# A 32-expert feed-forward step on one core: up products two steps in front of the down product

## The chip, the cores and the metric

The kernel runs on one core of a Trainium2 chip. The metric is the device time of one execution in microseconds. The kernel before took 3093.23 us, the median of three runs (3091.45 to 3097.17).

## The reference, cut to what matters

The program is a chain of six residual blocks on 2048 tokens of width 256: two 8-expert feed-forward steps, a state-space step, an attention step, and, twice, the 32-expert step that the change is about:

```python
scores = sigmoid(x @ gate_w)                       # 2048 x 32
topk_w, topk_i = top_k(scores, 6); topk_w /= sum(topk_w)
combine = one_hot(topk_i) weighted by topk_w        # 2048 x 32
g = einsum('td,edf->tef', x, wg)                    # 32 experts, d = 256, f = 96
u = einsum('td,edf->tef', x, wu)
act = silu(g) * u
routed = einsum('tef,efd,te->td', act, wd, combine)
out = routed + silu(x @ sg) * (x @ su) @ sd         # shared expert, f = 192
x = x + 0.5 * out
```

All 32 experts are computed for every token, and the weight of an expert that a token did not choose is 0.

## The kernel before, in words

Each of the two 32-expert steps (`ffn1`) is a row of stages with a barrier between them. The trace names them f4 and f6: `n` is the norm and the router, `m` the shared expert, and `x` the 32 experts (f4x and f6x). The change is in the class `FFN`, which does both the shared expert and the 32 experts.

The experts are taken in groups of four, which makes 384 hidden rows, three chunks of 128. There are eight groups, taken two at a time (the slots 0 and 1 of a round), so an x stage has four rounds. A round is a loop body of 24 steps: for each slot, for each of four blocks b of 512 tokens, for each of three chunks c. A stage has 96 steps. Every product is made of three passes over a high and a low part of both factors (`product`, L76), so one step is, on TensorE (PE):

- up: 6 matmuls of 512 columns into a PSUM bank G, and 6 into a bank U;
- down: 12 matmuls of 256 columns into `O`, two banks that gather the three chunks of a block.

Between them stands a chain over the other engines, with the steps numbered n and two buffers of each kind, taken in turn:

- ScalarE (ACT): `silu` of G (L597), then the high part `h_hi` of h (L600);
- VectorE (DVE): U times silu, in place (L688), then times the routing weights of this step (`lanes`), giving h (L692), then the low part `h_lo` = h - `h_hi` (L699); at a chunk with c = 0, behind `h_lo`, the read-out of the block before, `x += 0.5 * O`, in two halves (L668);
- GpSimd (POOL): `prepare` splits the next slot's weights into high and low parts, six instructions (L555, L558), once the slot's last down product of the round before is done;
- SyncE (SP): loads the lanes tile of step n + 6 once h of step n is written (L444), and the raw weights (L1232, L1235).

The order of PE is written out by hand: one up product ahead of the loop, then `up(i, n + 1)`, `down(i, n)`. The last round is written out behind the loop. The loop of DVE has its last read-out at the end of its body:

```python
                if c == 0 and n:
                    read_out(i, n - 1)
            read_out(i, N - 1)
```

`down` waits for `s_hlo` (L634 in front of its first matmul), and at c = 0 for `s_out`, which each half of a read-out raises by one: the first half before tile t = 0, the second before t = 2. `up` waits for `s_silu` and `s_h`, which give its banks free.

Of the kernel before, what the change touches and what calls it, by code (L numbers as in the profile page):

```python
# [493 lines left out]
class FFN(Part):  # L494
# [10 lines left out]
    def __init__(self, nc, M, s, tag, groups, NF, load, weight=None, lanes=None, loads=3):  # L505
        self.nc, self.M, self.groups, self.NF, self.load, self.weight, self.lanes = nc, M, groups, NF, load, weight, lanes
        self.beside = None
        self.NB = T // 512
        self.sizes = [min(P, NF - c) for c in range(0, NF, P)]
        self.NC = NC = len(self.sizes)  # L510
        self.two = two = 2 if groups > 1 else 1
        self.rounds = groups // two
        self.steps = [(slot, b, c) for slot in range(two) for b in range(self.NB) for c in range(NC)]
        self.N = len(self.steps)
        self.LOADED = loads * 16
        self.NW = len(self.full(0))

        def sb(name, shape, dt=F32):
            return s.sb(tag + name, shape, dt)

        self.raw = [[sb(f"raw_{w}{j}", [P, 2, NF]) for w in "gu"] + [sb(f"raw_d{j}", [P, NC, D])] for j in range(two)]
        self.wts = [[[sb(f"{w}_{q}{j}", [P, 2, NF], F32R) for q in ("hi", "lo")] for w in "gu"]
                    + [[sb(f"d_{q}{j}", [P, NC, D], F32R) for q in ("hi", "lo")]] for j in range(two)]
        self.sg = [sb(f"silu{j}", [P, 512]) for j in range(2)]
        self.hf = [sb(f"h{j}", [P, 512]) for j in range(2)]
        self.hr = [[sb(f"h_{q}{j}", [P, 512], F32R) for q in ("hi", "lo")] for j in range(2)]
        self.s_raw = [s.sem(f"{tag}raw{j}") for j in range(two)]
        (self.s_whi, self.s_wlo, self.s_g, self.s_u, self.s_silu) = (
            s.sem(tag + n) for n in ("w_hi", "w_lo", "g", "u", "silu"))
        (self.s_h, self.s_hhi, self.s_hlo, self.s_down, self.s_out, self.s_mul) = (  # L530
            s.sem(tag + n) for n in ("h", "h_hi", "h_lo", "down", "out", "mul"))

    def take_psum(self, s):
        self.psG = [s.ps(f"G{j}") for j in range(2)]
        self.psU = [s.ps(f"U{j}") for j in range(2)]
        self.psO = s.ps("O", (P, 1024))

    def full(self, slot):
# [22 lines left out]
    def sync(self, sp):  # L561
        raw, NW, two, rounds, load, N, lanes = self.raw, self.NW, self.two, self.rounds, self.load, self.N, self.lanes
        if rounds == 1:
            return
        with sp.Fori(0, rounds - 1) as i:
            for n in range(N):
                sp.wait_ge(self.s_h, i * N + (n + 3))
                lanes.load(sp, self, i, n + lanes.RING)
                if n % (N // two) == 2:
                    j = n // (N // two)  # L570
                    sp.wait_ge(self.s_wlo, i * (NW * two) + NW * (j + 1))
                    load(sp, raw[j], i * two + (two + j), self.s_raw[j])
        for n in range(N - lanes.RING):
            sp.wait_ge(self.s_h, (rounds - 1) * N + (n + 3))
            lanes.load(sp, self, rounds - 1, n + lanes.RING)

    def gpsimd(self, pool):
# [8 lines left out]

    def scalar(self, act):
        nc, sg, hf, hr, psG, N = self.nc, self.sg, self.hf, self.hr, self.psG, self.N
        rounds, steps, sizes = self.rounds, self.steps, self.sizes
        act.sem_inc(self.s_silu, 2)  # L590
        act.sem_inc(self.s_hhi, 2)
        with act.Fori(0, rounds) as i:
            for n, (slot, b, c) in enumerate(steps):
                k, j = sizes[c], n % 2
                act.wait_ge(self.s_g, i * N + (n + 1))
                act.wait_ge(self.s_h, i * N + (n + 1))
                nc.scalar.activation(sg[j][0:k, :], psG[j][0:k, :], ACT.Silu).then_inc(self.s_silu, 1)  # L597
                act.wait_ge(self.s_h, i * N + (n + 3))
                act.wait_ge(self.s_down, i * N + (n + N - 1))  # L599
                nc.scalar.activation(hr[j][0][0:k, :], hf[j][0:k, :], ACT.Copy).then_inc(self.s_hhi, 1)  # L600
                if self.beside:
                    self.beside.scalar_beside(act, n)

    def tensor(self, pe):
# [6 lines left out]
        def up(i, n):  # L611

            slot, b, c = steps[n % N]
            k, j = sizes[c], n % 2
# [12 lines left out]
        def down(i, n):  # L627
            slot, b, c = steps[n]
            k, j = sizes[c], n % 2
# [12 lines left out]
        up(0, 0)  # L642
        if rounds > 1:
            with pe.Fori(0, rounds - 1) as i:
                for n in range(N):
                    up(i, n + 1)
                    down(i, n)
        for n in range(N):
            if n + 1 < N:
                up(rounds - 1, n + 1)  # L650
            down(rounds - 1, n)
            if self.beside:
                self.beside.tensor_beside(pe, n)
# [1 line left out]
    def vector(self, dve):  # L655
        nc, sg, hf, hr, psU, psO, N = self.nc, self.sg, self.hf, self.hr, self.psU, self.psO, self.N
        two, rounds, steps, sizes, groups, weight = self.two, self.rounds, self.steps, self.sizes, self.groups, self.weight
        lanes = self.lanes
        x = self.M["x"]

        def read_out(i, n):
# [14 lines left out]
                if t % 2:  # L676
                    last.then_inc(self.s_out, 1)

        dve.sem_inc(self.s_h, 2)
        dve.sem_inc(self.s_out, 2)  # L680
        with dve.Fori(0, rounds) as i:  # L681
            for n, (slot, b, c) in enumerate(steps):
                k, j = sizes[c], n % 2
                dve.wait_ge(self.s_u, i * N + (n + 1))
                dve.wait_ge(self.s_silu, i * N + (n + 3))  # L685
                dve.wait_ge(self.s_hhi, i * N + (n + 1))  # L686
                if lanes:
                    nc.vector.tensor_tensor(sg[j][0:k, :], psU[j][0:k, :], sg[j][0:k, :], ALU.mult)\  # L688
                        .then_inc(self.s_mul, 1)
                    dve.wait_ge(self.s_mul, i * N + (n + 1))  # L690
                    dve.wait_ge(lanes.s_tile[n % lanes.RING], lanes.full(self, i, n))  # L691
                    nc.vector.tensor_tensor(hf[j][0:k, :], lanes.tiles[n % lanes.RING][0:k, :], sg[j][0:k, :], ALU.mult)\  # L692
                        .then_inc(self.s_h, 1)
                else:
                    nc.vector.tensor_tensor(hf[j][0:k, :], psU[j][0:k, :], sg[j][0:k, :], ALU.mult)\
                        .then_inc(self.s_h, 1)
                dve.wait_ge(self.s_hhi, i * N + (n + 3))
                dve.wait_ge(self.s_down, i * N + (n + N - 1))  # L698
                nc.vector.tensor_tensor(hr[j][1][0:k, :], hf[j][0:k, :], hr[j][0][0:k, :], ALU.subtract)\  # L699
                    .then_inc(self.s_hlo, 1)  # L700
                if self.beside:
                    self.beside.vector_beside(dve, n)
                if c == 0 and n:
                    read_out(i, n - 1)
            read_out(i, N - 1)


class FirstWeights(Part):
# [515 lines left out]
def ffn1(nc, M, name, gate, wg, wu, wd, sg, su, sd, y_rows=None):  # L1224
# [19 lines left out]
    with Stage(nc, name) as s:  # L1244
        lanes = Lanes(nc, s, E, F, PER)
        experts = FFN(nc, M, s, "e_", E // PER, PER * F, load, lanes=lanes, loads=5)
        with Stage(nc, name + "s") as s2:
# [1245 lines left out]
```

## Time and profile before

| | us |
|---|---|
| median of three runs | 3093.23 |
| the profiled execution | 3091.86 |
| its span | 3090.2 |
| stage f4x, first matmul to start of the last | 1646.9 to 2076.0 |
| stage f6x, first matmul to start of the last | 2652.1 to 3079.5 |

The profile is of one execution; its rows give a start in us from the start of the span, a duration in us, the engine, the line in the file, the tiles written and read, and in square brackets how long the engine had been idle before, and which instruction ended that. Durations of matmuls overlap, since they are pipelined: how fast PE goes is read from the distance between two starts. The granted clock is the share of full speed that TensorE was given in a stretch: 1.00 is 2.4 GHz, 0.50 is 1.2 GHz, and values between are a mix of the two levels.

### The profile page before, as it was taken

What the parts mean: (1) busy time and instruction counts of PE and PEld (TensorE: products, weight loads), DVE (VectorE), ACT (ScalarE), POOL (GpSimd) and SP (SyncE); (2) the same over time, 40 slices, a digit from 0 to 9 for tenths busy, and PEclk for the clock granted to TensorE, in tenths of its full rate; (3) what the DMA queues carried; (4) which work ended last, traced back from release to release, by engine and by line L of the source; (5) the groups of instructions that cost most, each with busy time, mean ns of one, the idle gap of its engine ahead of it and who ended that gap; (6) DMA issues with size and microseconds to landing.
All of it is one profiled execution on the core that took longest, in us unless ns stands there. A gap on an engine that the chain in (4) does not pass through costs nothing. (4 is left out here: it accounts for less than half of the span.)

```text
span 3090.2 us, 47344 instructions
## 1 busy us (share of the span) xinstructions
PE 2771.6 (90%) x14144; PEld 1966.4 (64%) x14144; DVE 2015.3 (65%) x3579; ACT 1358.8 (44%) x3256; POOL 1388.6 (45%) x1434
## 2 busy tenths in 40 slices
PE   5997499999999999499958999988999996899998
PEld 2664267677677776266537888875455544788887
DVE  5322689989899999522264666565888875466655
ACT  2221355556566565222132222225988893222222
POOL 1332277677577767233231212104888883121210
PEclk8998699999999999599979999998999997999999
DMA  6112200000000000511132222210000001232222
GB/s 230 42 45 62 48 14 1 15 14 11 5 14 14 7 9 1 199 39 42 32 94 74 82 85 71 76 51 1 1 1 0 0 0 39 75 85 83 70 76 62
DMA packets 143857, 144.48 MB, mean 47 GB/s; under 512 B 64765, under 2 KB 106270, under 8 KB 143590
## 3 DMA queue, kind: packets, MB, share of 16 engines
q1 hardware_dynamic: 131942, 119.17, 13.1%
q0 software_dynamic: 7488, 18.63, 1.9%
q10 hardware_dynamic: 4224, 4.19, 0.4%
q8 instruction: 100, 1.64, 0.2%
q14 instruction: 103, 0.84, 0.1%
HBM read 126.72 MB, written 17.05 MB: 47 GB/s over the span
## 5 line engine op out<-in xcount | busy, mean ns | idle before, releaser
L1492 POOL TENSOR_TENSOR atm_probs_lo<-atm_probs,atm_probs_hi 128x512 fp32r<-128x512 f32 x256 | 329.4, 1311 | 72.6 <-ACT atm_probs_hi L1612 72.5
L600 ACT ACTIVATE f_e_h_hi<-f_e_h 128x512 fp32r<-128x512 f32 x192 | 121.4, 632 | 508.5 <-DVE f_e_h L692 508.5
L555 POOL TENSOR_TENSOR f_e_g_hi<-f_e_raw_g,zero 128x768 fp32r<-128x768 f32 x16 | 23.5, 1467 | 600.3 <-PE f4x_O L76 257.9
L2122 POOL TENSOR_TENSOR ssmm_mix<-ssmm_decay,ssmm_cb 128x512 f32<-128x512 f32 x128 | 189.2, 1478 | 191.1 <-DVE ssmm_decay L2383 177.8
L699 DVE TENSOR_TENSOR f_e_h_lo<-f_e_h,f_e_h_hi 128x512 fp32r<-128x512 f32 x192 | 151.4, 788 | 161.9 <-ACT f_e_h_hi L600 158.4
L2360 DVE SCALAR_TENSOR_TENSOR ssmm_conv<-ssmm_padded,ssm_conv_w_x,ssmm_conv 128x512 f32<-128x512 f32 x198 | 213.1, 1076 | 48.9 <-ACT ssmm_conv L2292 46.6
L1659 DVE TENSOR_REDUCE atm_row_max<-atm_S 128x1 f32<-128x512 f32 x256 | 168.3, 677 | 16.1 <-PE atm_S L1533 15.8
L1611 ACT ACTIVATE atm_probs<-atm_T 128x512 f32<-128x512 f32 x256 | 154.3, 603 | 41.5 <-PE atm_T L1552 40.4
L692 DVE TENSOR_TENSOR f_e_h<-f_lanes,f_e_silu 128x512 f32<-128x512 f32 x192 | 155.8, 812 | 9.5
L1612 ACT ACTIVATE atm_probs_hi<-atm_T 128x512 fp32r<-128x512 f32 x256 | 155.6, 608 | 0.0
L2383 DVE TENSOR_TENSOR_SCAN ssmm_decay<-ssmm_ps_decay,head_delta 128x512 f32<-128x512 f32 x128 | 154.9, 1210 | 0.0
L2229 PEld LDWEIGHTS ssmm_ps_y<-ssmm_xdt,ssmm_mix 128*128 128x128 f32 x1024 | 126.3, 194 | 32.5 <-issue 32.5
L2229 PE MATMUL ssmm_ps_y<-ssmm_xdt,ssmm_mix 128*128 128x64 f32 x1024 | 140.8, 281 | 0.0
L1552 PE MATMUL atm_T<-atm_q_shifted,atm_k_stack 64*128 64x512 f32 x256 | 127.4, 498 | 4.7 <-ACT atm_probs_hi L1612 4.5
L1533 PE MATMUL atm_S<-atm_k_stack,atm_q_stack 64*128 64x512 f32 x256 | 126.5, 497 | 2.0 <-DVE atm_row_max L1659 1.1
L2126 POOL TENSOR_TENSOR ssmm_xdt_decayed<-ssmm_xdt,ssmm_decay 128x256 f32<-128x256 f32 x128 | 126.4, 988 | 0.0
L76 PE MATMUL f4x_O<-f_e_d_hi,f_e_h_hi 128*128 128x256 f32 x384 | 111.6, 291 | 14.9 <-DVE f_e_h_lo L699 14.4
L76 PE MATMUL f6x_O<-f_e_d_hi,f_e_h_hi 128*128 128x256 f32 x384 | 111.2, 289 | 14.1 <-DVE f_e_h_lo L699 13.6
L688 DVE TENSOR_TENSOR f_e_silu<-f4x_U,f_e_silu 128x512 f32<-128x512 f32 x96 | 66.2, 690 | 86.7 <-PE f4x_U L76 86.6
L688 DVE TENSOR_TENSOR f_e_silu<-f6x_U,f_e_silu 128x512 f32<-128x512 f32 x96 | 66.2, 690 | 85.0 <-PE f6x_U L76 84.9
L2134 POOL TENSOR_TENSOR ssmm_y_sum<-ssmm_y,ssmm_x_skip 128x256 f32<-128x256 f32 x128 | 97.0, 758 | 50.6 <-DVE ssmm_y L2403 31.4
L2328 ACT ACTIVATE ssmm_x_skip<-ssmm_ps_x,ssm_d_skip 128x64 f32<-128x64 f32 x512 | 118.7, 314 | 0.2 <-issue 0.2
(661 smaller groups left out, 8785.4 us busy)
## 6 DMA issues: line engine op xcount, KB each, us to landing
f_lanes<-f_weight_rows SPq DMA_DIRECT2D x128, 192.0 KB, 2.8
f_lanes<-f_weight_rows SPq DMA_DIRECT2D x128, 128.0 KB, 2.9
f_w_g<-in_L_ffn_w_dram SPq DMA_DIRECT2D x16, 512.0 KB, 8.6
f_w_u<-in_L_ffn_w_dram SPq DMA_DIRECT2D x16, 512.0 KB, 9.2
f_w_d<-in_L_ffn_w_dram SPq DMA_DIRECT2D x16, 512.0 KB, 10.0
f_lanes<-f_weight_rows SPq DMA_DIRECT2D x128, 64.0 KB, 2.0
f_e_raw_g<-in_L_ffn_wg_dram SPq DMA_DIRECT2D x32, 192.0 KB, 3.2
f_e_raw_u<-in_L_ffn_wu_dram SPq DMA_DIRECT2D x32, 192.0 KB, 3.7
```

Source lines behind the costliest of these rows:

```text
L76: last = nc.tensor.matmul(out, lhs[a], rhs[b], start=start and n == 0, stop=stop and n == len(PASSES) - 1, **kw)
L688: nc.vector.tensor_tensor(sg[j][0:k, :], psU[j][0:k, :], sg[j][0:k, :], ALU.mult)\
L692: nc.vector.tensor_tensor(hf[j][0:k, :], lanes.tiles[n % lanes.RING][0:k, :], sg[j][0:k, :], ALU.mult)\
L699: nc.vector.tensor_tensor(hr[j][1][0:k, :], hf[j][0:k, :], hr[j][0][0:k, :], ALU.subtract)\
L1492: nc.gpsimd.tensor_tensor(pr[j][1][:, :], pT[j][:, :], pr[j][0][:, :], ALU.subtract)\
L1611: nc.scalar.activation(pT[j][:, :], psT[u % 2][:, :], ACT.Exp, scale=HD ** -0.5)
L1612: nc.scalar.activation(pr[j][0][:, :], psT[u % 2][:, :], ACT.Exp, scale=HD ** -0.5).then_inc(s_exp, 1)
L1659: nc.vector.tensor_reduce(mx[n % 2][:, at:at + 1], psS[u % 2][:, :], AX, ALU.max).then_inc(s_mx, 1)
L2122: nc.gpsimd.tensor_tensor(mt[j][:, :, :], lt[j][:, :, :], cb[j][:, :].unsqueeze(1).to_broadcast([P, HG, P]), ALU.mult)\
L2229: last = nc.tensor.matmul(psY[:, h * PD:(h + 1) * PD], mt[j][:, h, :], xdt[j][:, h, :], start=True, stop=True)
L2360: nc.vector.scalar_tensor_tensor(acc[j][0:m, :], xr[j][0:m, t:t + L], w[:, col, t], acc[j][0:m, :], ALU.mult, ALU.add).then_inc(s_cv if k ...
L2383: nc.vector.tensor_tensor_scan(lt[j][:, :, :].rearrange("p h i -> p (h i)"), psA[:, :], delta[:, :], 0.0, ALU.mult, ALU.add).then_inc(s_sc ...
```

## The change

With lanes (the 32 experts) there are now R = 3 buffers of each kind, and 3 + 3 + 2 PSUM banks; the shared expert keeps R = 2. PE runs R - 1 = 2 up products ahead of a down product. DVE multiplies the routing weights into the silu first, and U into that, waiting for U only in front of the second. The read-out of a block comes one step later, at c = R - 2 = 1; that of the last block of a round is taken inside the next round, so the first round is written out and the loop holds the other three. The buffers for silu and h are taken in the stage that uses them. The core of the diff:

```diff
+        self.R = 3 if lanes else 2
...
-                sp.wait_ge(self.s_h, i * N + (n + 3))
+                sp.wait_ge(self.s_h, i * N + (n + self.R + 1))
...
-        act.sem_inc(self.s_silu, 2)
-        act.sem_inc(self.s_hhi, 2)
+        act.sem_inc(self.s_silu, R)
+        act.sem_inc(self.s_hhi, R)
...
-                act.wait_ge(self.s_h, i * N + (n + 3))
-                act.wait_ge(self.s_down, i * N + (n + N - 1))
+                act.wait_ge(self.s_h, i * N + (n + R + 1))
+                act.wait_ge(self.s_down, i * N + (n + N - R + 1))
...
-        up(0, 0)
+        ahead = self.R - 1
+        for n in range(ahead):
+            up(0, n)
         if rounds > 1:
             with pe.Fori(0, rounds - 1) as i:
                 for n in range(N):
-                    up(i, n + 1)
+                    up(i, n + ahead)
                     down(i, n)
         for n in range(N):
-            if n + 1 < N:
-                up(rounds - 1, n + 1)
+            if n + ahead < N:
+                up(rounds - 1, n + ahead)
             down(rounds - 1, n)
...
-        with dve.Fori(0, rounds) as i:
+        def whole(i, first):
             for n, (slot, b, c) in enumerate(steps):
-                k, j = sizes[c], n % 2
-                dve.wait_ge(self.s_u, i * N + (n + 1))
-                dve.wait_ge(self.s_silu, i * N + (n + 3))
+                k, j = sizes[c], n % self.R
+                dve.wait_ge(self.s_silu, i * N + (n + R + 1))
                 dve.wait_ge(self.s_hhi, i * N + (n + 1))
                 if lanes:
-                    nc.vector.tensor_tensor(sg[j][0:k, :], psU[j][0:k, :], sg[j][0:k, :], ALU.mult)\
+                    dve.wait_ge(lanes.s_tile[n % lanes.RING], lanes.full(self, i, n))
+                    nc.vector.tensor_tensor(sg[j][0:k, :], lanes.tiles[n % lanes.RING][0:k, :], sg[j][0:k, :], ALU.mult)\
                         .then_inc(self.s_mul, 1)
                     dve.wait_ge(self.s_mul, i * N + (n + 1))
-                    dve.wait_ge(lanes.s_tile[n % lanes.RING], lanes.full(self, i, n))
-                    nc.vector.tensor_tensor(hf[j][0:k, :], lanes.tiles[n % lanes.RING][0:k, :], sg[j][0:k, :], ALU.mult)\
-                        .then_inc(self.s_h, 1)
-                else:
-                    nc.vector.tensor_tensor(hf[j][0:k, :], psU[j][0:k, :], sg[j][0:k, :], ALU.mult)\
-                        .then_inc(self.s_h, 1)
-                dve.wait_ge(self.s_hhi, i * N + (n + 3))
-                dve.wait_ge(self.s_down, i * N + (n + N - 1))
+                dve.wait_ge(self.s_u, i * N + (n + 1))
+                nc.vector.tensor_tensor(hf[j][0:k, :], psU[j][0:k, :], sg[j][0:k, :], ALU.mult)\
+                    .then_inc(self.s_h, 1)
+                dve.wait_ge(self.s_hhi, i * N + (n + R + 1))
+                dve.wait_ge(self.s_down, i * N + (n + N - R + 1))
...
-                if c == 0 and n:
-                    read_out(i, n - 1)
-            read_out(i, N - 1)
+                if c == R - 2 and n >= (R - 1 if first else 0):
+                    read_out(i, n - R + 1)
+
+        whole(0, True)
+        if rounds > 1:
+            with dve.Fori(1, rounds) as i:
+                whole(i, False)
+        read_out(rounds - 1, N - 1)
```

How the instructions stand now is seen at two places. The first is VectorE at the border between two rounds of f6x. Before, the end of the loop body; `silu`, `h`, `h_lo` are the buffers, `O` the down product's banks, and the names in brackets are semaphores' names by number, not by use:

```order
L688 TENSOR_TENSOR f6_e_silu1<-f6x_U1,f6_e_silu1 128x512 [waits f1n_stat,f1_const,f1_xn_rows]
L692 TENSOR_TENSOR f6_e_h1<-f6_lanes5,f6_e_silu1 128x512 [waits load_const16,f1n_shift]
L698 REGISTER_ALU [waits f1n_stat]
L699 TENSOR_TENSOR f6_e_h_lo1<-f6_e_h1,f6_e_h_hi1 128x512 [waits f1n_veps]
L664 REGISTER_ALU
L668 SCALAR_TENSOR_TENSOR x<-f6x_O,x 128x512 [waits f1n_veps]
L668 SCALAR_TENSOR_TENSOR x<-f6x_O,x 128x512
L681 REGISTER_ALU
L681 COMPARE_AND_BRANCH
```

Now, the second step (n = 1) of the loop body, which holds that read-out of the round before:

```order
L691 TENSOR_TENSOR f6x_silu1<-f6_lanes1,f6x_silu1 128x512 [waits in_x2,f1n_stat]
L695 TENSOR_TENSOR f6x_h1<-f6x_U1,f6x_silu1 128x512 [waits f1_xn_rows,f1n_shift]
L698 REGISTER_ALU [waits f1n_stat]
L699 TENSOR_TENSOR f6x_h_lo1<-f6x_h1,f6x_h_hi1 128x512 [waits f1n_veps]
L667 REGISTER_ALU
L671 SCALAR_TENSOR_TENSOR x<-f6x_O,x 128x512 [waits f1n_veps]
L671 SCALAR_TENSOR_TENSOR x<-f6x_O,x 128x512
```

The two halves of the read-out have moved from the end of a round to behind `h_lo` of step 1 of the next, and U is read by the second multiply instead of the first.

The second place is TensorE in front of its loop in f6x. Before, one up product (G0, U0) and then the loop, which begins with that of step 1:

```order
L76 MATMUL f6x_U0<-xT_hi1,f6_e_u_lo0 128x512
L644 UNCONDITIONAL_BRANCH
L644 ISA
L76 MATMUL f6x_G1<-xT_hi1,f6_e_g_hi0 128x512 [waits f1_const]
L76 MATMUL f6x_G1<-xT_lo1,f6_e_g_hi0 128x512
```

Now, two up products (the second is G1, U1), and the loop begins with that of step 2:

```order
L76 MATMUL f6x_U1<-xT_hi1,f6_e_u_lo0 128x512
L647 UNCONDITIONAL_BRANCH
L647 ISA
L76 MATMUL f6x_G2<-xT_hi1,f6_e_g_hi0 128x512 [waits f1_const]
L76 MATMUL f6x_G2<-xT_lo1,f6_e_g_hi0 128x512
```

From there on every down product has two up products of later steps ahead of it, where it had one.

## Rows read from the trace of the kernel before

**Rows 1.** The page's first part: busy time, share of the span, instructions
```profile
PE 2771.6 (90%) x14144; PEld 1966.4 (64%) x14144; DVE 2015.3 (65%) x3579; ACT 1358.8 (44%) x3256; POOL 1388.6 (45%) x1434
```
**Rows 2.** Windows: stretch, us, busy of PE PEld DVE ACT POOL, PEclk, DMA, GB/s
```profile
2652.50:2665.00 12.50, 10.40 (x40) 8.17 (x40) 5.37 (x6) 2.34 (x4) 9.38 (x6) 0.79 0.11 35
...
2690.00:2702.50 12.50, 12.50 (x74) 11.02 (x73) 7.43 (x11) 3.65 (x7) 0.00 (x0) 1.00 0.20 64
...
1646.90:1654.30 7.40, 7.39 (x24) 5.74 (x24) 2.24 (x2) 0.60 (x1) 7.40 (x5) 0.74 0.19 34
...
2767.40:2770.10 2.70, 2.70 (x12) 2.70 (x13) 2.06 (x2) 0.50 (x1) 2.70 (x2) 0.50 0.14 52
```
**Rows 3.** Waits of TensorE, f4x and f6x: us in total, times, longest
```profile
PE f4x_O L76 <- DVE f_e_h_lo L699: 14.4, 8, 2.9
...
PE f6x_O L76 <- DVE f_e_h_lo L699: 13.6, 8, 2.8
```
**Rows 4.** The tiles' first and last starts: G and O of f6x
```profile
L76 PE MATMUL f6x_G<-xT_hi,f_e_g_hi x192: 389/396/764, 2652.1 to 3072.8; 128*128 128x512 f32 x192
...
L76 PE MATMUL f6x_O<-f_e_d_hi,f_e_h_lo x384: 278/283/416, 2662.9 to 3079.5; 128*128 128x256 f32 x192
...
L76 PE MATMUL f4x_O<-f_e_d_hi,f_e_h_lo x384: 278/283/419, 1657.8 to 2076.0; 128*128 128x256 f32 x192
```
**Rows 5.** Timeline, TensorE: first G of f4x, and of two steps of f6x
```profile
1646.91 0.77 PE L76 MATMUL f4x_G<-xT_hi,f_e_g_hi 128*128 128x512 f32 x1 [9.42 <-ACTq L590]
...
2693.36 0.40 PE L76 MATMUL f6x_G<-xT_hi,f_e_g_hi 128*128 128x512 f32 x1
...
2697.53 0.40 PE L76 MATMUL f6x_G<-xT_hi,f_e_g_hi 128*128 128x512 f32 x1
```
**Rows 6.** Timeline of one undisturbed step of f6x: chain from U to h_lo
```profile
2696.10 0.28 PE L76 MATMUL f6x_O<-f_e_d_hi,f_e_h_hi 128*128 128x256 f32 x1
...
2696.46 0.69 DVE L688 TENSOR_TENSOR f_e_silu<-f6x_U,f_e_silu 128x512 f32<-128x512 f32 x1 [1.21 <-PE f6x_U L76]
...
2697.19 0.69 DVE L692 TENSOR_TENSOR f_e_h<-f_lanes,f_e_silu 128x512 f32<-128x512 f32 x1
...
2698.75 0.69 DVE L699 TENSOR_TENSOR f_e_h_lo<-f_e_h,f_e_h_hi 128x512 fp32r<-128x512 f32 x1 [0.87 <-ACT f_e_h_hi L600]
```
**Rows 7.** Timeline at the end of the first round of f6x
```profile
2761.91 1.29 DVE L668 SCALAR_TENSOR_TENSOR x<-f6x_O,x 128x512 f32<-128x512 f32 x2 [2.64 <-PE f6x_O L76]
...
2767.40 0.57 PE L76 MATMUL f6x_O<-f_e_d_hi,f_e_h_hi 128*128 128x256 f32 x1 [2.78 <-DVE f_e_h_lo L699]
```
**Rows 8.** Timeline at the change of slot in a round, f6x
```profile
2708.99 0.69 DVE L688 TENSOR_TENSOR f_e_silu<-f6x_U,f_e_silu 128x512 f32<-128x512 f32 x1 [1.21 <-PE f6x_U L76]
...
2710.41 1.47 POOL L555 TENSOR_TENSOR f_e_g_hi<-f_e_raw_g,zero 128x768 fp32r<-128x768 f32 x1 [48.53 <-PE f6x_O L76]
...
2711.37 1.06 DVE L699 TENSOR_TENSOR f_e_h_lo<-f_e_h,f_e_h_hi 128x512 fp32r<-128x512 f32 x1 [0.87 <-ACT f_e_h_hi L600]
2712.35 1.28 DVE L668 SCALAR_TENSOR_TENSOR x<-f6x_O,x 128x512 f32<-128x512 f32 x2
...
2716.51 1.48 DVE L699 TENSOR_TENSOR f_e_h_lo<-f_e_h,f_e_h_hi 128x512 fp32r<-128x512 f32 x1 [0.78 <-ACT f_e_h_hi L600]
...
2718.04 0.39 PE L76 MATMUL f6x_O<-f_e_d_hi,f_e_h_hi 128*128 128x256 f32 x1 [0.51 <-DVE f_e_h_lo L699]
```
**Rows 9.** Timeline at the start of f4x and at the end of f6x
```profile
1652.67 1.84 POOL L558 TENSOR_TENSOR f_e_u_lo<-f_e_raw_u,f_e_u_hi 128x768 fp32r<-128x768 f32 x1
...
1652.75 2.31 DVE L692 TENSOR_TENSOR f_e_h<-f_lanes,f_e_silu 128x512 f32<-128x512 f32 x1
...
1657.41 0.40 PE L76 MATMUL f4x_O<-f_e_d_hi,f_e_h_hi 128*128 128x256 f32 x1 [2.95 <-DVE f_e_h_lo L699]
...
3078.11 0.39 PE L76 MATMUL f6x_O<-f_e_d_hi,f_e_h_hi 128*128 128x256 f32 x1 [1.64 <-DVE f_e_h_lo L699]
```
**Rows 10.** DMA issues: engine, count, KB each, median us to landing
```profile
f_lanes<-f_weight_rows SPq DMA_DIRECT2D x128, 192.0 KB, 2.8
```

More of the change, by code:

```diff
@@ L523, in __init__ @@
                     + [[sb(f"d_{q}{j}", [P, NC, D], F32R) for q in ("hi", "lo")]] for j in range(two)]
-        self.sg = [sb(f"silu{j}", [P, 512]) for j in range(2)]
-        self.hf = [sb(f"h{j}", [P, 512]) for j in range(2)]
-        self.hr = [[sb(f"h_{q}{j}", [P, 512], F32R) for q in ("hi", "lo")] for j in range(2)]
         self.s_raw = [s.sem(f"{tag}raw{j}") for j in range(two)]
@@ L531, in __init__, with take_buffers @@
             s.sem(tag + n) for n in ("h", "h_hi", "h_lo", "down", "out", "mul"))
-    def take_psum(self, s):
-        self.psG = [s.ps(f"G{j}") for j in range(2)]
-        self.psU = [s.ps(f"U{j}") for j in range(2)]
+    def take_buffers(self, s):
+        self.sg = [s.sb(f"silu{j}", [P, 512]) for j in range(self.R)]
+        self.hf = [s.sb(f"h{j}", [P, 512]) for j in range(self.R)]
+        self.hr = [[s.sb(f"h_{q}{j}", [P, 512], F32R) for q in ("hi", "lo")] for j in range(self.R)]
+        self.psG = [s.ps(f"G{j}") for j in range(self.R)]
+        self.psU = [s.ps(f"U{j}") for j in range(self.R)]
         self.psO = s.ps("O", (P, 1024))
@@ L573, in sync @@
         for n in range(N - lanes.RING):
-            sp.wait_ge(self.s_h, (rounds - 1) * N + (n + 3))
+            sp.wait_ge(self.s_h, (rounds - 1) * N + (n + self.R + 1))
             lanes.load(sp, self, rounds - 1, n + lanes.RING)
@@ L588, in scalar @@
         nc, sg, hf, hr, psG, N = self.nc, self.sg, self.hf, self.hr, self.psG, self.N
-        rounds, steps, sizes = self.rounds, self.steps, self.sizes
-        act.sem_inc(self.s_silu, 2)
-        act.sem_inc(self.s_hhi, 2)
+        rounds, steps, sizes, R = self.rounds, self.steps, self.sizes, self.R
+        act.sem_inc(self.s_silu, R)
+        act.sem_inc(self.s_hhi, R)
         with act.Fori(0, rounds) as i:
             for n, (slot, b, c) in enumerate(steps):
-                k, j = sizes[c], n % 2
+                k, j = sizes[c], n % self.R
                 act.wait_ge(self.s_g, i * N + (n + 1))
@@ L613, in up @@
             slot, b, c = steps[n % N]
-            k, j = sizes[c], n % 2
+            k, j = sizes[c], n % self.R
             toks = slice(b * 512, (b + 1) * 512)
@@ L628, in down @@
             slot, b, c = steps[n]
-            k, j = sizes[c], n % 2
+            k, j = sizes[c], n % self.R
             pe.wait_ge(self.s_hlo, i * N + (n + 1))
@@ L657, in vector @@
         two, rounds, steps, sizes, groups, weight = self.two, self.rounds, self.steps, self.sizes, self.groups, self.weight
-        lanes = self.lanes
+        lanes, R = self.lanes, self.R
         x = self.M["x"]
@@ L677, in read_out @@
                     last.then_inc(self.s_out, 1)
-        dve.sem_inc(self.s_h, 2)
+        dve.sem_inc(self.s_h, R)
         dve.sem_inc(self.s_out, 2)
-        with dve.Fori(0, rounds) as i:
+        def whole(i, first):
             for n, (slot, b, c) in enumerate(steps):
-                k, j = sizes[c], n % 2
-                dve.wait_ge(self.s_u, i * N + (n + 1))
-                dve.wait_ge(self.s_silu, i * N + (n + 3))
+                k, j = sizes[c], n % self.R
+                dve.wait_ge(self.s_silu, i * N + (n + R + 1))
                 dve.wait_ge(self.s_hhi, i * N + (n + 1))
                 if lanes:
-                    nc.vector.tensor_tensor(sg[j][0:k, :], psU[j][0:k, :], sg[j][0:k, :], ALU.mult)\
+                    dve.wait_ge(lanes.s_tile[n % lanes.RING], lanes.full(self, i, n))
+                    nc.vector.tensor_tensor(sg[j][0:k, :], lanes.tiles[n % lanes.RING][0:k, :], sg[j][0:k, :], ALU.mult)\
                         .then_inc(self.s_mul, 1)
                     dve.wait_ge(self.s_mul, i * N + (n + 1))
-                    dve.wait_ge(lanes.s_tile[n % lanes.RING], lanes.full(self, i, n))
-                    nc.vector.tensor_tensor(hf[j][0:k, :], lanes.tiles[n % lanes.RING][0:k, :], sg[j][0:k, :], ALU.mult)\
-                        .then_inc(self.s_h, 1)
-                else:
-                    nc.vector.tensor_tensor(hf[j][0:k, :], psU[j][0:k, :], sg[j][0:k, :], ALU.mult)\
-                        .then_inc(self.s_h, 1)
-                dve.wait_ge(self.s_hhi, i * N + (n + 3))
-                dve.wait_ge(self.s_down, i * N + (n + N - 1))
+                dve.wait_ge(self.s_u, i * N + (n + 1))
[3 more added lines that the diff above has]
+                dve.wait_ge(self.s_down, i * N + (n + N - R + 1))
                 nc.vector.tensor_tensor(hr[j][1][0:k, :], hf[j][0:k, :], hr[j][0][0:k, :], ALU.subtract)\
@@ L1255, in ffn1 @@
             with Stage(nc, name + "m") as m:
-                shared.take_psum(m)
+                shared.take_buffers(m)
                 route = Route(nc, M, m, score, E, 6)
@@ L1260, in ffn1 @@
         with Stage(nc, name + "x") as m:
-            experts.take_psum(m)
+            experts.take_buffers(m)
             run_block(nc, experts)
```

## The prediction

> **What bounds the kernel now.** I began with the page's busy times: TensorE is at work in 90% of the span, VectorE in 65% [rows 1], so it is TensorE's pauses that a change of order can give back. The changed code with three buffers runs in two stages only, f4x and f6x. In the windows of such a stage the reader sees TensorE without a pause (12.50 of 12.50 us) at full clock, 1.00, while VectorE is busy 7.43 of 12.50 and ScalarE 3.65 [rows 2]: undisturbed steps are bound by the matmuls alone. One step takes 4.18 us, from the start of G at 2693.36 to the next at 2697.53 [rows 5], and the change leaves each of its 24 matmuls as it is. So a stage can't be shorter than 96 x 4.18 = 401.3 us. It takes more: f4x goes from 1646.9 to 2076.0 and 0.1 for its last matmul, 429.2 us [rows 4, 5]; f6x from 2652.1 to 3079.5, 427.5 us [rows 4]. That leaves 27.9 and 26.2 us that are not matmuls at full speed.
>
> The waits of TensorE say where about half of that is: eight waits for `h_lo` in each stage, 14.4 and 13.6 us [rows 3]. The timelines give their kinds. At the stage's start the first down product waits 2.95 us [rows 9], since only one up product covers the first chain. At a round's end DVE first waits for the last down product, reads it out for 1.29 us, and only then begins the chain of the next round's first step: TensorE stands for 2.78 us [rows 7], three times in a stage. At a change of slot POOL's `prepare` holds up DVE, and TensorE waits 0.51 us [rows 8], three times. At the stage's end the last down product waits 1.64 us [rows 9]. The remainder is clock: after the wait of 2.78 us the down product runs at a granted clock of 0.50, the lower level [rows 2].
>
> **What goes.** The slack of a down product is what TensorE has to do between U of its step and itself. Before: a down product and an up product, one step, 4.18 us. The chain behind U is, counted from the start of the down product that follows U: DVE begins 0.36 later, `h_lo` ends at 2698.75 + 0.69, which is 3.34 us after 2696.10 [rows 6]. That fits by 0.8 us and anything more breaks it. Now:
> - slack is two steps, 8.36 us;
> - the chain is shorter by the multiply with the weights, which goes in front of the wait for U: it needs only the silu and the lanes tile. From U on, h, `h_hi` and `h_lo` remain, so `h_lo` ends near 3.34 - 0.73 = 2.61 us (0.73 is 2697.19 - 2696.46, one multiply and its handoff [rows 6]). I price the moved multiply at nothing: it lies under U's six matmuls, and if that cover were gone it would cost 0.73 of a slack of over 5;
> - the read-out at a round's end no longer stands before the next round's first steps.
>
> So the waits for `h_lo` all go, with the half speed that follows them. What stays is the low clock at the start, from the pause at the barrier ahead: mean clock 0.74 over 7.40 us, 1.9 us lost, in f4x, and 0.79 over 12.5 us, 2.6, in f6x [rows 2]; and small hitches behind no release, for which I leave 0.2 each. Gain: 27.9 - 1.9 - 0.2 = 25.8 and 26.2 - 2.6 - 0.2 = 23.4, together **49.2 us**. Of this 14.4 + 13.6 = 28.0 are waits, 21.2 clock, handoffs and waits too short to be listed.
>
> The same number of instructions is issued on every queue. SP's wait for h has moved with R, so a lanes tile is still fetched when h of its step is written, six steps (25 us) before its use, against 2.8 us to land [rows 10]. POOL's `prepare` of the next slot starts as before and has to be done one step earlier, 46 instead of 50 us on: its six instructions, at 1.47 [rows 8] to 1.84 [rows 9] each and their waits for DVE, come to some 11.5 us, covered four times over. DVE's first round is written out, which adds code and no work. The shared expert keeps two buffers, and only the order of two waits is turned there: nothing. The end of each stage is as before, last down product, then read-out.
>
> **What the change adds: one wait.** The read-out of a block now comes behind `h_lo` one step on, and the next block's first down product needs its first half. From the start S of a block's last down product: `h_lo` of the step in hand ends at S + 2.61, the first half of the read-out (0.64, half of 1.28 [rows 8]) at 3.25, the handoff to TensorE (2716.51 + 1.48 to 2718.04 [rows 8]) takes 0.05 to 0.1. TensorE wants it at S + 4.18, the second half 0.7 later. Undisturbed blocks fit with 0.8 us over.
>
> Disturbed ones may not. `prepare` starts with the end of the last down product of a slot: DVE began that step at 2708.99, so S is 2708.63, and POOL starts at 2710.41, S + 1.78 [rows 8]. `h_lo` would start at S + 2.61 - 0.69 = S + 1.92, just behind it. The trace has a DVE multiply with two SBUF inputs that began 0.08 us behind a POOL instruction of 1.84: it took 2.31 and ended 0.55 after POOL's [rows 9]. By that row `h_lo` ends at 1.78 + 1.47 + 0.55 = 3.80, the half read-out at 4.44, and TensorE, with 0.1 of handoff, waits 0.36 to 0.4 us. POOL prepares six more slots per stage behind a last down product (three at a change of slot, three at a round's end): 12 x 0.38 = **4.6 us** given back. The other end is the `h_lo` that ran beside POOL's first instruction before, 1.06 us, or the 1.48 beside a later one [rows 8]: with 1.48 the half is there at 4.14, no wait, 0. I take 4.6, since the 2.31 is the row with the same order of starts, POOL just ahead.
>
> The Trainium skill (SBUF — State Buffer, "Who interferes with whom") has VectorE with two SBUF inputs and a GpSimd instruction that reads SBUF exclude each other for a whole instruction, and whoever starts first wins. By that rule the sum is 44.6; by the duration of 1.06, taken as it stands, 49.2. The 2.31 of [rows 9] speaks for the rule, and the read-outs at 1.28 for two, beside POOL [rows 8], agree with what it says of instructions with one SBUF input.
>
> **The sum.** 49.2 - 4.6 = 44.6 us. The profiled execution took 3091.86 us, which gives 3047.3; from the median of the runs, 3093.23, it would be 3048.6. I take 3048.
>
> **The rivals.**
> - *POOL's lock does not bite* (`h_lo` gets in first, or is through before POOL's next): no new wait, 3091.9 - 49.2 = 3042.7. For it: 0.14 us decide the order. Against: S + 1.78 is earlier than S + 1.92 in the rows. Chance 0.25.
> - *The clock falls nevertheless.* The waits go, but some pause at each round's end (the loop's jump, the read-out) still drops the clock. Then of 49.2 only 28.0 to 35 is gained: with the 4.6 off, near 3062. For it: the clock did fall after pauses [rows 2]; against: the pause ahead of the drop was one of 2.78 us [rows 7], and none so long is left. Chance 0.10.
> - *The read-out is late at every block.* It is behind a chain now, where before it came as soon as the down product was done. A stage has 31 blocks after its first, so 62 in all; d us late each cost 62 x d. With d = 0.3, near 3064. Chance 0.07. **Slower** it gets from 49.2/62 = 0.8 us late on, which means a half read-out 1.6 us later than I reckon, at S + 4.9: at d = 1 it is 3091.9 - 49.2 + 62 = 3104.7. For it: DVE's queue is strictly in order, and a wait of ScalarE or for a bank would add up in it. Against: 7.43 of 12.50 busy [rows 2]. Chance 0.03.
> - *The change does not do what it says*: a buffer count too low or a wait off by one keeps TensorE one step ahead. Then 3092. The instructions' order shows two up products ahead, so 0.02.
>
> **How the numbers follow.** The forecast has 0.53. The likeliest case is 3048, with the unlocked one at 3042.7 and 1.5 us for the phase of the clock at the stages' borders below it, so the low end is 3041; above, the clock case ends the range at 3062. Left out are the late read-outs, the slower one and no change, and a part of the clock case. A measurement of this kernel can tell some 0.2% (6 us) from no change; every case but two is faster by more: faster 0.95, the same 0.02, slower 0.03.
>
> **What would show it.** Right: the list of TensorE's waits in f4x and f6x has no `h_lo`; the starts of G stay 4.18 apart across a round's end; the granted clock is 1.00 from some 6 us into a stage to its end; each stage is 404 to 407 us from first to last matmul; at six blocks per stage O waits some 0.4 us for the read-out of x; `h_lo` there lasts about 1.9 us. Wrong: a wait for x at all blocks, a clock under 1 inside the stages, a wait for the weights (POOL) or for lanes, or a stage longer than 410 us.

## The result, and the profile after

The changed kernel takes 3055.72 us, the median of four runs (3053.44 to 3057.63), against 3092.44 before (3091.45 to 3097.17): a ratio of 0.9872, interval 0.9857 to 0.9887. That is 36.7 us less. The forecast was 3048 with a range of 3041 to 3062, so the time lies inside, and the gain is 8 us smaller than the 44.6 forecast. The profiled execution took 3055.75 us, its span 3054.0.

The same views as before, of the kernel after. First the busy times, to set beside [rows 1]:

```profile
PE 2763.7 (90%) x14144; PEld 1961.3 (64%) x14144; DVE 2027.5 (66%) x3579; ACT 1359.9 (45%) x3256; POOL 1391.6 (46%) x1434
```

The counts are the same to the instruction. DVE has 12 us more busy time with the same work, the first sign that something holds its instructions up.

TensorE's waits in f6x (us in total, times, longest), where [rows 3] had `h_lo` with 13.6 us in 8. The read-out's line, with 1.3 us in 6, is the same in f4x:

```profile
PE f6x_G L76 <- ACTq L591: 9.4, 1, 9.4
PE f6x_O L76 <- DVE x L671: 1.3, 6, 0.4
```

No wait for `h_lo` is left. The wait of 9.4 us is that at the barrier ahead of the stage, as before. The stage's length, from first and last starts of the tiles, against [rows 4]:

```profile
L76 PE MATMUL f6x_G<-xT_hi,f_e_g_hi x192: 389/396/767, 2635.2 to 3037.2; 128*128 128x512 f32 x192
...
L76 PE MATMUL f6x_O<-f_e_d_hi,f6x_h_lo x384: 278/283/288, 2646.3 to 3043.4; 128*128 128x256 f32 x192
```

With 0.1 us for the last matmul, f6x is now 408.3 us long (427.5 before) and f4x as well (429.2), 40.1 less in both together. The windows (busy us of PE, PEld, DVE, ACT, POOL, then the granted clock) of 400 us of f6x, before and after:

```profile
2670.00:3070.00 400.00, 389.67 (x2187) 339.01 (x2186) 242.54 (x335) 111.62 (x183) 69.05 (x36) 0.98 0.27 76
```

```profile
2640.00:3040.00 400.00, 398.42 (x2265) 347.92 (x2264) 260.21 (x348) 115.77 (x190) 75.28 (x39) 1.00 0.25 77
```

The first row is of the kernel before, the second of the one after: the mean clock over these 400 us is 1.00 in place of 0.98, and TensorE pauses for 1.6 us in 400.

Most of what is left between 408.3 us and the floor of 401.3 (e1, below, has 403.2 in f6x) is seen at places like a round's end, in the timeline of the kernel after (start, duration, engine and line, tiles, idle time before and its releaser):

```profile
2744.25 0.40 PE L76 MATMUL f6x_G<-xT_hi,f_e_g_hi 128*128 128x512 f32 x1
...
2744.50 1.47 POOL L556 TENSOR_TENSOR f_e_g_hi<-f_e_raw_g,zero 128x768 fp32r<-128x768 f32 x1 [38.61 <-PE f6x_O L76]
2744.73 1.78 DVE L699 TENSOR_TENSOR f6x_h_lo<-f6x_h,f6x_h_hi 128x512 fp32r<-128x512 f32 x1 [0.86 <-ACT f6x_h_hi L601]
...
2746.43 1.27 DVE L671 SCALAR_TENSOR_TENSOR x<-f6x_O,x 128x512 f32<-128x512 f32 x2
...
2748.70 0.40 PE L76 MATMUL f6x_G<-xT_hi,f_e_g_hi 128*128 128x512 f32 x1
...
2749.67 1.83 POOL L559 TENSOR_TENSOR f_e_g_lo<-f_e_raw_g,f_e_g_hi 128x768 fp32r<-128x768 f32 x1
2749.89 2.17 DVE L699 TENSOR_TENSOR f6x_h_lo<-f6x_h,f6x_h_hi 128x512 fp32r<-128x512 f32 x1 [0.78 <-ACT f6x_h_hi L601]
...
2751.47 2.29 POOL L559 TENSOR_TENSOR f_e_u_lo<-f_e_raw_u,f_e_u_hi 128x768 fp32r<-128x768 f32 x1
2751.98 2.33 DVE L691 TENSOR_TENSOR f6x_silu<-f_lanes,f6x_silu 128x512 f32<-128x512 f32 x1
...
2755.91 0.69 DVE L699 TENSOR_TENSOR f6x_h_lo<-f6x_h,f6x_h_hi 128x512 fp32r<-128x512 f32 x1 [0.87 <-ACT f6x_h_hi L601]
...
2757.06 0.40 PE L76 MATMUL f6x_G<-xT_hi,f_e_g_hi 128*128 128x512 f32 x1
...
2759.40 1.28 DVE L671 SCALAR_TENSOR_TENSOR x<-f6x_O,x 128x512 f32<-128x512 f32 x2
...
2760.14 0.39 PE L76 MATMUL f6x_O<-f_e_d_hi,f6x_h_hi 128*128 128x256 f32 x1 [0.16 <-DVE x L671]
...
2761.68 0.40 PE L76 MATMUL f6x_G<-xT_hi,f_e_g_hi 128*128 128x512 f32 x1
```

The reader is to see two things. `h_lo` starts 0.23 us behind POOL's first instruction and takes 1.78 us in place of 0.69; the read-out behind it is late for the next block, and this step of TensorE takes 4.45 us from G to G (2744.25 to 2748.70). And then, which the forecast did not have, DVE falls behind while POOL's six instructions go on, 11.5 us in all: `h_lo` takes 2.17, the first multiply 2.33. The read-out of the following block, three steps on, starts at 2759.40 and is late too, though POOL has finished; that step takes 4.62 us (2757.06 to 2761.68).

The six listed waits for x are all of this second kind. The wait at the disturbed block itself is too short to be in the list and shows only in the distance of G. So the list agrees with the forecast's "at six blocks per stage" by coincidence: the forecast meant the first kind.

The first change of slot in each stage goes another way. Here it is in f6x:

```profile
2693.76 0.69 DVE L699 TENSOR_TENSOR f6x_h_lo<-f6x_h,f6x_h_hi 128x512 fp32r<-128x512 f32 x1 [0.77 <-ACT f6x_h_hi L601]
...
2693.80 1.98 POOL L556 TENSOR_TENSOR f_e_g_hi<-f_e_raw_g,zero 128x768 fp32r<-128x768 f32 x1 [48.28 <-PE f6x_O L76]
...
2709.28 0.39 PE L76 MATMUL f6x_O<-f_e_d_hi,f6x_h_hi 128*128 128x256 f32 x1 [0.37 <-DVE x L671]
```

`h_lo` starts 0.04 us ahead of POOL and takes its usual 0.69, and the disturbed block is on time. But POOL's own first instruction now takes 1.98 us in place of 1.47, its burst ends 12.1 us after its start in place of 11.5, and the following block is late all the same: TensorE waits 0.37 us, and its step takes 4.81.

### The profile page after: what moved, and what is told of

Its sections match the earlier page's. It is cut to its first block and busy times, and to the rows that moved or that the text cites. A ratio compares the mean times of both kernels' runs of the same rounds, so it can differ in the third digit from the quotient of the medians.

```text
span 3054.0 us, 47284 instructions
## 1 busy us (share of the span) xinstructions
PE 2763.7 (90%) x14144; PEld 1961.3 (64%) x14144; DVE 2027.5 (66%) x3579; ACT 1359.9 (45%) x3256; POOL 1391.6 (46%) x1434
## 5 line engine op out<-in xcount | busy, mean ns | idle before, releaser
L601 ACT ACTIVATE f6x_h_hi<-f6x_h 128x512 fp32r<-128x512 f32 x96 | 60.6, 632 | 191.6 <-DVE f6x_h L695 191.6
L601 ACT ACTIVATE f4x_h_hi<-f4x_h 128x512 fp32r<-128x512 f32 x96 | 60.6, 632 | 191.5 <-DVE f4x_h L695 191.5
L699 DVE TENSOR_TENSOR f6x_h_lo<-f6x_h,f6x_h_hi 128x512 fp32r<-128x512 f32 x96 | 81.6, 850 | 79.3 <-ACT f6x_h_hi L601 79.3
L699 DVE TENSOR_TENSOR f4x_h_lo<-f4x_h,f4x_h_hi 128x512 fp32r<-128x512 f32 x96 | 81.6, 850 | 78.7 <-ACT f4x_h_hi L601 78.7
L691 DVE TENSOR_TENSOR f4x_silu<-f_lanes,f4x_silu 128x512 f32<-128x512 f32 x96 | 79.8, 831 | 65.5 <-ACT f4x_silu L598 65.3
L691 DVE TENSOR_TENSOR f6x_silu<-f_lanes,f6x_silu 128x512 f32<-128x512 f32 x96 | 79.8, 831 | 64.9 <-ACT f6x_silu L598 64.7
L76 PE MATMUL f6x_O<-f_e_d_hi,f6x_h_hi 128*128 128x256 f32 x384 | 109.3, 285 | 1.6 <-DVE x L671 1.3
```

The lines of the kernel that those rows point to most:

```text
L76: last = nc.tensor.matmul(out, lhs[a], rhs[b], start=start and n == 0, stop=stop and n == len(PASSES) - 1, **kw)
L691: nc.vector.tensor_tensor(sg[j][0:k, :], lanes.tiles[n % lanes.RING][0:k, :], sg[j][0:k, :], ALU.mult)\
```

## The experiments

All lengths of f4x and f6x below are from the tiles' first and last starts in each kernel's trace, both stages added; the kernel before has 856.7 us, the one after 816.6. "The rest" is the span less these.

**e4, the changed kernel again**, on the chip of e1 to e3.

> The changed kernel once more, beside the others on the same chip: 3055.7, within 2 us, and the same waits for x (six listed per stage, 1.3 us).

Measured 3055.44 us (3052.21 to 3056.76), ratio 0.9856 (0.9831 to 0.9882); stages 815.4, the rest 2235.1; waits for x 1.3 us in 6. As expected.

**e1, the read-out between h and `h_lo`.**

```diff
+                if lanes:
+                    if c == R - 2 and n >= (R - 1 if first else 0):
+                        read_out(i, n - R + 1)
                 dve.wait_ge(self.s_hhi, i * N + (n + R + 1))
                 dve.wait_ge(self.s_down, i * N + (n + N - R + 1))
                 nc.vector.tensor_tensor(hr[j][1][0:k, :], hf[j][0:k, :], hr[j][0][0:k, :], ALU.subtract)\
...
-                if c == R - 2 and n >= (R - 1 if first else 0):
-                    read_out(i, n - R + 1)
+                if not lanes:
+                    if c == R - 2 and n >= (R - 1 if first else 0):
+                        read_out(i, n - R + 1)
```

> The changed kernel with one thing moved: at c = 1 the read-out stands between h and h_lo, where DVE waits for ScalarE anyway, instead of behind h_lo. My theory (the 1.3 us of listed waits for x, some 4.4 us per stage by the starts of G, come from the read-out queueing behind an h_lo that POOL's lock holds up): all waits for x go, a stage is 403.8 us, and the kernel takes 3055.7 - 8.8 = 3047. Rival (the read-out only changes places with h_lo, and the wait turns up as one for h_lo, or the first read-out instruction is late behind the down product): 3053 to 3060 with waits for h_lo in the list.

Measured 3044.64 us (3037.72 to 3045.49), ratio 0.9821 (0.9799 to 0.9842), and a second time (e9, below) 3041.29, ratio 0.9828 (0.9805 to 0.9850). The stages are 807.1 us, 9.5 less than after (8.3 less than e4), and no wait for x or `h_lo` is in the list. The place behind POOL's start, in the timeline of e1:

```profile
2730.19 1.29 DVE L671 SCALAR_TENSOR_TENSOR x<-f6x_O,x 128x512 f32<-128x512 f32 x2 [0.59 <-PE f6x_O L76]
2730.24 1.47 POOL L556 TENSOR_TENSOR f_e_g_hi<-f_e_raw_g,zero 128x768 fp32r<-128x768 f32 x1 [38.52 <-PE f6x_O L76]
2731.39 0.85 DVE L702 TENSOR_TENSOR f6x_h_lo<-f6x_h,f6x_h_hi 128x512 fp32r<-128x512 f32 x1
...
2735.62 2.17 DVE L702 TENSOR_TENSOR f6x_h_lo<-f6x_h,f6x_h_hi 128x512 fp32r<-128x512 f32 x1 [0.78 <-ACT f6x_h_hi L601]
...
2743.57 1.28 DVE L671 SCALAR_TENSOR_TENSOR x<-f6x_O,x 128x512 f32<-128x512 f32 x2
```

The read-out starts when the down product is done, in the 0.6 us in which DVE had nothing to do, and runs beside POOL at its usual 1.29. POOL still holds up `h_lo` (2.17), which has two steps of slack. The intervals of the two ratios, e1's and e4's, overlap, since the kernel before scatters by 17 us on that chip; the kernels' own times do not (3037.72 to 3045.49 against 3052.21 to 3056.76). The stages' lengths, 807.1 and 806.3 in two traces against 816.6 and 815.4 in two, show that the gain lies there.

**e2, POOL's later `prepare` made small.** The kernel leaves out most of the splitting of weights in rounds 2 to 4: 8 columns of each chunk in place of all.

```diff
+        full = [(n, at[:2] + (slice(0, 8),)) for n, at in self.full(j)] if small else self.full(j)
...
-                    self.prepare(pool, i, j)
+                    self.prepare(pool, i, j, True)
```

> The changed kernel with POOL's work inside the loop cut down: each of prepare's six instructions in rounds 2 to 4 (and slot 1 of them) takes 8 columns instead of 768 or more, so that those weights are not refreshed in full; all waits and counts stay. My theory (POOL holding up DVE makes all the new waits): none of the waits for x is left, G keeps 4.18 us through, 3055.7 - 8.8 = 3047. Rival (the later place of the read-out is too late by itself at some blocks): waits for x of 0.3 to 0.6 us stay, 3052 or more.

Measured 3043.82 us (3041.18 to 3048.87), ratio 0.9818 (0.9790 to 0.9845); stages 807.1 us, no wait for x. The read-out stands where the change put it, and it is not late by itself: without POOL's work none of the waits arises. The 9.5 us are all POOL's.

**e3, the last read-out of a round back at the loop's end**, with everything else of the change.

```diff
-                if c == R - 2 and n >= (R - 1 if first else 0):
+                if c == R - 2 and n >= R - 1:
                     read_out(i, n - R + 1)
-        whole(0, True)
-        if rounds > 1:
-            with dve.Fori(1, rounds) as i:
-                whole(i, False)
-        read_out(rounds - 1, N - 1)
+        with dve.Fori(0, rounds) as i:
+            whole(i, True)
+            read_out(i, N - 1)
```

> The changed kernel with only the last read-out of a round put back to the end of the loop body (three buffers and two up products ahead stay). Theory A (moving this read-out is what frees the rounds' ends, depth alone does not): DVE waits there for the last down product, reads out for 1.3 us and begins the next round's first chain late; h_lo comes 1.7 us late undisturbed and up to 4 with POOL's lock, six times, and the clock falls again after some of them: 3055.7 plus 12 to 36, so 3068 to 3092. Theory B (two up products ahead cover it): no wait for h_lo, 3055 to 3058.

Measured 3089.03 us (3080.37 to 3092.49), ratio 0.9962 (0.9945 to 0.9978); stages 851.5. Theory A. The timeline of e3 at a round's end:

```profile
2758.22 1.29 DVE L671 SCALAR_TENSOR_TENSOR x<-f6x_O,x 128x512 f32<-128x512 f32 x2 [7.56 <-PE f6x_O L76]
2758.26 1.47 POOL L556 TENSOR_TENSOR f_e_g_hi<-f_e_raw_g,zero 128x768 fp32r<-128x768 f32 x1 [39.34 <-PE f6x_O L76]
2759.42 0.85 DVE L691 TENSOR_TENSOR f6x_silu<-f_lanes,f6x_silu 128x512 f32<-128x512 f32 x1
...
2761.86 1.71 DVE L699 TENSOR_TENSOR f6x_h_lo<-f6x_h,f6x_h_hi 128x512 fp32r<-128x512 f32 x1 [0.86 <-ACT f6x_h_hi L601]
...
2763.70 0.38 PE L76 MATMUL f6x_O<-f_e_d_hi,f6x_h_hi 128*128 128x256 f32 x1 [2.78 <-DVE f6x_h_lo L699]
```

DVE stands for 7.56 us at the read-out, with U of two further steps lying ready, and TensorE then waits 2.78 us, the very wait of [rows 7]. Two up products ahead do not help there while DVE's queue waits for the last down product first. What the second step ahead takes away elsewhere (no wait for `h_lo` is left at the stage's start, its end or the changes of slot) is given back by a new wait, nearly all of it behind the rounds' ends, where DVE comes late to the next block's read-out:

```profile
PE f6x_O L76 <- DVE x L671: 5.5, 6, 2.0
```

**e5, R = 2 for the experts too**: one up product ahead and two buffers, with the new order on DVE.

```diff
-        self.R = 3 if lanes else 2
+        self.R = 2
```

> The changed kernel with R = 2 for the 32 experts too: one up product ahead, two buffers, but the read-out across the round's end and the new order of the multiplies kept. Theory A (the order on DVE carries most of the gain): the 2.8 us waits at the rounds' ends are gone and the clock stays up; what comes back are the waits at the stage's start (some 2 us), its end (0.9) and beside POOL (about 1 us, six times a stage): 3061 to 3067. Theory B (the depth carries it): the long waits come back, 3080 or more.

Measured 3066.37 us (3063.78 to 3068.65), ratio 0.9911 (0.9894 to 0.9927); stages 827.6. Its waits and its clock in f6x:

```profile
PE f6x_O L76 <- DVE f6x_h_lo L699: 4.6, 7, 1.1
```

```profile
2650.00:3050.00 400.00, 395.27 (x2248) 343.57 (x2247) 256.71 (x345) 114.22 (x187) 72.64 (x38) 1.00 0.26 77
```

Theory A again: with one step ahead the order on DVE alone (the moved read-out and the multiplies) brings 29.1 of the 40.1 us in the stages. The waits of up to 1.1 us that are back leave the clock at 1.00.

**e6, only the read-out at the round's end moved** (R = 2, and the multiplies in the order of before).

```diff
-        self.R = 3 if lanes else 2
+        self.R = 2
...
-                if lanes:
-                    dve.wait_ge(lanes.s_tile[n % lanes.RING], lanes.full(self, i, n))
-                    nc.vector.tensor_tensor(sg[j][0:k, :], lanes.tiles[n % lanes.RING][0:k, :], sg[j][0:k, :], ALU.mult)\
...
+                if lanes:
+                    nc.vector.tensor_tensor(sg[j][0:k, :], psU[j][0:k, :], sg[j][0:k, :], ALU.mult)\
```

> As one_ahead (R = 2), and the multiplies in the old order too: against the kernel before only the read-out at a round's end is moved into the next round. Theory A: the rounds' ends no longer wait 2.8 us but under 1, no drop of the clock inside a stage: about 3092 - 2 x (8.3 + 5) = 3066, and 3062 to 3072 as the range. Theory B: over 3085.

Measured 3073.88 us (3067.87 to 3075.54), ratio 0.9932 (0.9915 to 0.9948), a little slower than the 3066 of my sum and past the upper end of its range by 2 us; stages 836.5. f6x waits 7.6 us for `h_lo` in eight, the longest 2.8 at the stage's start. Behind that one the clock was down once more, which the expectation did not have: 0.51 from 2654.1 to 2657.5. From 2660 on it is 1.00, and the waits at the rounds' ends are 0.5 us:

```profile
2660.00:3050.00 390.00, 386.10 (x2194) 334.93 (x2194) 246.02 (x335) 111.31 (x182) 69.23 (x36) 1.00 0.27 78
```

**e7, only the order of the multiplies** (R = 2, read-out at the loop's end): e3's and e5's edits together.

> The kernel before with the routing weights multiplied into the silu first, nothing else: R = 2, the last read-out of a round at the end of the loop body. The chain is 0.73 us shorter: waits for h_lo at the start, the end and the six disturbed places shrink by up to 0.7 each, at the rounds' ends by 0.7 if the first multiply could be early, but DVE comes to it behind the read-out, so they stay: 3092.4 - 2 x (0.7 x 5) = 3085, range 3082 to 3091. Rival (the moved multiply is at POOL's mercy in front of U and gives nothing): 3092.

Measured 3084.35 us (3080.47 to 3089.60), ratio 0.9975 (0.9965 to 0.9986); stages 849.6. As expected.

**e8, the changed kernel with the multiplies in the order of before**: e6's second edit alone.

> The changed kernel with the multiplies in the old order (U first, then the routing weights). The chain behind U is 0.73 us longer, so the half read-out is there at S + 4.0 to 4.1 where TensorE wants it at S + 4.18: by my sum undisturbed blocks just fit, 3055 to 3058. Rival (the margin is not there): 0.1 to 0.3 us at each of 62 blocks, 3062 to 3074.

Measured 3056.20 us (3050.21 to 3060.04), ratio 0.9879 (0.9860 to 0.9897); stages 817.0. With two steps ahead the order of the multiplies is worth nothing. The waits for x that are listed are even fewer, 0.7 us in four in f6x; one of 0.2 us for `h_lo` is back at each stage's end.

The last three ran on one chip:

**e9, e1's kernel again.**

> The kernel of e1 once more, as the partner of the next two on this chip: both stages 807 us together, no waits for x or h_lo; the whole 3040 to 3046, since the stages outside f4x and f6x scatter by some us.

Measured 3041.29 us (3038.46 to 3042.28), ratio 0.9828 (0.9805 to 0.9850); stages 806.3.

**e10, e1's place of the read-out with R = 2.**

> e1's place of the read-out, but R = 2: one up product ahead, two buffers. If the second up product ahead is still of use once the read-out is out of the way: h_lo now stands behind the read-out and ends 3.7 us into a step of 4.18, undisturbed it fits, beside POOL it doesn't; waits for h_lo at the start, the end and six disturbed places, the two stages together about 825 to 835 us, the whole 3060 to 3070. Rival (with this order one step of slack is enough): 807 to 812 us, the whole under 3050.

Measured 3071.44 us (3061.74 to 3076.55), ratio 0.9931 (0.9904 to 0.9958); stages 829.1; 6.9 and 7.0 us of waits for `h_lo`, eight in each stage. The median is 1.4 us over the range I gave, the stages inside theirs. The second step of slack is needed.

**e11, e1's place of the read-out with the multiplies in the order of before.**

> e1's place of the read-out and three buffers, with the multiplies in the old order. The chain behind U is 0.73 us longer, under a slack of 8.36 us: no wait, 807 us for the two stages together, the whole as e9 within 5 us. Rival (the order of the multiplies carries part of e1's gain): 2 us or more per stage longer.

Measured 3047.04 us (3037.18 to 3054.09), ratio 0.9857 (0.9831 to 0.9882); stages 807.7. Its four runs scatter by 17 us, more than any other's, and its median is 0.8 us outside the 5 I allowed; its stages are e9's within 1.4. One wait of 0.2 us for `h_lo` at each stage's end is in the list, where none was expected.

The two stages' lengths, side by side, are a table of parts (read-out at the round's end / order of the multiplies / up products ahead):

| | U first | routing weights first |
|---|---|---|
| end of loop, one ahead | 856.7 (before) | 849.6 (e7) |
| end of loop, two ahead | not run | 851.5 (e3) |
| next round, one ahead | 836.5 (e6) | 827.6 (e5) |
| next round, one ahead, between h and `h_lo` | not run | 829.1 (e10) |
| next round, two ahead | 817.0 (e8) | 816.6, 815.4 (after, e4) |
| next round, two ahead, between h and `h_lo` | 807.7 (e11) | 807.1, 806.3 (e1, e9) |

Read downwards: moving the round's last read-out takes 20 to 22 us with one ahead, the second step ahead 11 to 20 more, but only then (849.6 to 851.5 without), and the read-out's place within a step 8 to 9.5, but only with two ahead (827.6 to 829.1 with one). Read across: the multiplies' order is worth 7 to 9 with one ahead and nothing with two.

## Why the prediction was right, and where its sum was off

- **The bound and the floor** were right: 96 steps of 4.18 us and what the low clock at the start takes. e1 has 807.1, and the forecast's sum without new waits gives 856.7 - 49.2 = 807.5.
- **What goes**, 49.2 us, is right to a microsecond by the same comparison: e2, in which only POOL's work is missing, has 856.7 - 807.1 = 49.6. The waits for `h_lo` are all gone, and the clock is 1.00 over 400 us of f6x.
- **The new wait** was named with the first of its two places and with its mechanism, and mis-sized. The step that failed is the term 12 x 0.38 = 4.6 us. It measures 9.1 by the stages (49.2 - 40.1), 9.5 against e1 and e2. Per block the size was about right: the round's end shown above has 4.45 us, 0.27 over 4.18, and the five late disturbed blocks of a stage lie between 0.27 and 0.37. But the count was wrong. The sum has POOL disturb one block each time. It leaves DVE so far behind that the following block's read-out, 14.9 us after POOL's start, is late as well, and that costs more: 0.43 to 0.45 us, and 0.63 at the first place of each stage. So 11 steps of a stage are late where the sum has six, 4.4 us by the starts of G in f6x where it has 2.3.
- **The cover of the moved multiply** holds where it is cheap: with two ahead its order is worth nothing (e8), as the pricing said. That this multiply is the one that waits longest for POOL (2.33 us) was not in the sum; it is a part of DVE's delay.
- **The rest of the kernel** was taken as fixed. It was 2233.4 us in the profile before and 2237.4 after: 4.0 us, the other part of the shortfall in the profiled times. Those stages have the same instructions. The eleven other traces put it between 2227.7 (e11) and 2239.4 (e5), and the changed kernel's own second trace at 2235.1, so nothing here ties the 4 us to the change. The attention stage is one place where it arises, 448.8 us and 450.8, the same 1728 matmuls, with the clock one hundredth lower:

```profile
2118.80:2567.60 448.80, 420.34 (x1728) 218.94 (x1728) 355.83 (x543) 378.03 (x721) 356.85 (x322) 0.98 0.00 1
```

```profile
2100.50:2551.30 450.80, 423.21 (x1728) 219.80 (x1728) 354.74 (x543) 378.52 (x721) 356.96 (x322) 0.97 0.00 1
```

What decides how that clock falls in a given execution stays open.

- **The rivals.** The unlocked case (no new wait) did not come, and e2 shows the time that it stood for. Its condition did come at the first place of each stage, where `h_lo` got in 0.04 us ahead of POOL; the following block was 0.63 us late even so. To be first there is not enough, and the rival had its price wrong. The clock did not fall. The read-out is late at disturbed blocks and those behind them only; nothing of the slower case was seen, since the 0.8 us of margin hold at undisturbed blocks, and still do with a chain 0.73 longer (e8).
- **The signs.** That no `h_lo` is in the list and that the clock is 1.00 came as written, and `h_lo` there lasts 1.78 us (1.96 at the later changes of slot) where about 1.9 was written. Two did not: the starts of G across a round's end are 4.45 us apart and not 4.18, and the stages are 408.3 us and not 404 to 407, both by the new wait.
- **The range** reached up to 3062 for the clock case, which did not come. That 3055.7 lies inside owes something to that room: what lengthened the time was the second late block and 4 us elsewhere, and the range was not made for either.
- The sum did not say which edit brings what, and the title of the change puts the depth first. The runs put the moved read-out first.

The Trainium skill (SBUF — State Buffer, "Who interferes with whom") has whoever starts first take the shared port for a whole instruction. By that rule, applied to one block each time, the sum was 44.6; the trace agrees with the rule (1.78, 2.17 and 2.33 us for DVE instructions that started behind one of POOL's, each ending 0.54 to 0.56 us after it) and the size was missed in the count of blocks, not in the rule.

## What to carry to other kernels

A queue that waits for the end of one block before it starts the next block's chain can undo a further buffer, as it did the third one here (e3): look first at what stands in front of the chain in the slow engine's own order, then at the depth. When a wait is moved, follow the disturbance until its engine has caught up, not until the disturber has finished. And put an instruction that waits for something else, such as a read-out, into the gap in which its engine waits anyway: here between h and `h_lo`, which gives the fastest kernel of those that leave nothing out, 3044.6 and 3041.3 us in two measurements.

## What the hardware did that I had not expected

DVE instructions with two SBUF inputs and POOL's took turns for the 11.5 us of a burst, each waiting for one of the other's: DVE's stretched from 0.69 to 2.33 us and POOL's from 1.47 to 1.92 and from 1.83 to 2.29. Which came first was a matter of hundredths of a microsecond: `h_lo` was 0.04 us ahead of POOL at a stage's first such place and 0.06 to 0.23 behind it at the five later ones.

And the length of a pause did not settle by itself whether the clock fell. In the kernel before it fell at all six waits of 2.7 to 2.8 us at the rounds' ends (0.98 over 400 us of f6x). In f6x of e3 there are three such waits, and it fell at one of them: from 2764 to 2772, behind the wait that is shown, it was 1.00, and it was 0.50 from 2779.7 to 2783.1, behind a wait for x of 1.9 us. Behind waits of up to 1.2 us in e5 it stayed at 1.00. These runs do not show what decides.
